# First attention: loads in a new order, keys and queries in two buffers, and a part of a weight split moved into the first experts

**Profile.** One profiled execution on the slowest core, in us unless ns is written; L12 is line 12 of the kernel. 1 busy time (PEld: TensorE's weight loads), 2 busy tenths in 40 slices (PEclk: granted clock), 3 DMA queues, 4 the chain that ended last, 5 costly groups with the idle time before them and its releaser, 6 DMA issues. The chain is left out here.

```text
span 359.1 us, 7510 instructions; the slowest of 8 cores (350.5 to 359.1 us)
## 1 busy us (share of the span) xinstructions
PE 316.7 (88%) x2874; PEld 255.7 (71%) x2874; DVE 262.6 (73%) x555; ACT 214.1 (60%) x367; POOL 142.3 (40%) x111
## 2 busy tenths in 40 slices
PE   0659969699999989899989999989699999999994
PEld 0448757567877768586877988868668787888883
DVE  2658676868768757845598939899468898777876
ACT  1555885555664644454485583845487778777770
POOL 2178887404655895442545675645000000000000
PEclk9999996789999999999999999999699999999998
DMA  3932142000000000000320321200025000700000
GB/s 65 276 116 61 41 168 75 0 4 0 2 0 1 2 1 0 0 3 0 119 60 9 111 62 60 62 4 0 2 33 205 0 2 3 204 32 29 0 1 31
DMA packets 7572, 16.55 MB, mean 46 GB/s; under 512 B 2016, under 2 KB 2656, under 8 KB 7536
## 3 DMA queue, kind: packets, MB, share of 16 engines
q1 hardware_dynamic: 5952, 11.80, 11.0%
q0 software_dynamic: 1152, 4.19, 3.7%
q10 hardware_dynamic: 432, 0.07, 0.1%
HBM read 15.50 MB, written 0.56 MB: 45 GB/s over the span
## 5 line engine op out<-in xcount | busy, mean ns | idle before, releaser
L955 POOL TENSOR_TENSOR e_hidden_lo<-e_hidden,e_hidden_hi 128x512 fp32r<-128x512 f32 x32 | 41.7, 1306 | 42.9 <-ACT e_hidden_hi L972 42.6
L1666 DVE TENSOR_TENSOR e_hidden_lo<-e_active,e_hidden_hi 128x512 fp32r<-128x512 f32 x64 | 43.6, 690 | 13.5 <-ACT e_hidden_hi L1626 11.4
L1635 ACT ACTIVATE e_active<-work,b_sb 128x512 f32<-128x512 f32 x48 | 32.8, 687 | 14.1 <-PE work L1781 13.0
L1037 DVE TENSOR_TENSOR e_raised<-e_up,e_gated 128x512 f32<-128x512 f32 (+1 forms) x34 | 23.4, 689 | 22.0 <-PE e_up L868 16.4
L972 ACT ACTIVATE e_hidden_hi<-e_hidden 128x512 fp32r<-128x512 f32 x34 | 21.3, 628 | 19.6 <-DVE e_hidden L1019 19.3
L982 ACT ACTIVATE e_gated<-e_gate 128x512 f32<-128x512 f32 (+1 forms) x34 | 20.2, 594 | 20.9 <-PE e_gate L868 20.8
L1626 ACT ACTIVATE e_hidden_hi<-e_active 128x512 fp32r<-128x512 f32 x48 | 29.8, 620 | 0.0
L1325 ACT ACTIVATE a_probs<-a_probs 128x1024 f32<-128x1024 f32 x8 | 8.5, 1061 | 22.5 <-DVE a_probs L1211 22.5
L1019 DVE TENSOR_TENSOR e_hidden<-e_spread,e_raised 128x512 f32<-128x512 f32 x32 | 21.8, 680 | 0.0
L1779 PE MATMUL work<-zT_hi,w_hi 128*128 128x512 f32 x48 | 19.5, 407 | 0.1
L464 POOL TENSOR_TENSOR a_probs<-a_probs,a_rden 128x1024 f32<-128x1024 f32 x8 | 15.2, 1902 | 11.2 <-DVE a_rden L545 11.2
(11 more groups left out here) (278 smaller groups left out, 993.9 us busy)
## 6 DMA issues: line engine op xcount, KB each, us to landing
a_staging<-in_w_moe POOLq DMA_DIRECT2D x8, 512.0 KB, 3.8
e_spread<-f_rows SPq DMA_DIRECT2D x16, 256.0 KB, 6.5
fa_q<-in_w_attn SPq DMA_DIRECT2D x4, 512.0 KB, 5.9
kept_staging<-in_w_moe SPq DMA_DIRECT2D x3, 640.0 KB, 5.9
a_staging<-in_w_moe SPq DMA_DIRECT2D x2, 640.0 KB, 5.8
out<-x_sb SPq DMA_DIRECT2D x2, 256.0 KB, 2.0
x_sb<-in_x SPq DMA_DIRECT2D x1, 384.0 KB, 9.1
ctxT_sb<-in_ctxT SPq DMA_DIRECT2D x1, 384.0 KB, 8.9
```

Source lines behind the costliest of these rows:

```text
L955: pool.tensor_tensor(hidden_lo[:, g % RING, :], hidden[:, g % RING, :], hidden_hi[:, g % RING, :].bitcast(F32), ALU.subtract).then_inc(hid ...
L1037: dve.tensor_tensor(raised[0:m, g % 2, :], up[0:m, g % 2, :], gated[0:m, g % 2, :], ALU.mult).then_inc(raised_ready, 1)
L1635: act.activation(active[:, q % 4, :], up_bank(q), ACT.Gelu, bias=s.b1[:, q:q + 1]).then_inc(active_ready, 1)
L1666: dve.tensor_tensor(lo, active[:, g % 4, :], hi.bitcast(F32), ALU.subtract).then_inc(lo_ready, 1)
```

**Old kernel.**

| | us |
|---|---|
| median of 3 timed runs | 359.08 (358.2 to 359.19) |
| profiled execution, its own time | 360.88 |
| span of the profile, slowest core (core 7) | 359.1 |
| spans of the 8 cores | 350.5 to 359.1 |
| busy in the span: PE / DVE / ACT / POOL | 316.7 / 262.6 / 214.1 / 142.3 |

**Task.**

```python
x = x + tanh(g_xattn[0]) * attention_0(ln(x), ctx)        # 16 heads of 8, with biases
x = x + tanh(g_ffn[0])   * experts_0(ln(x))               # 32 experts, top 8 of 4 of 8 groups, + a shared one
x = x + tanh(g_xattn[1]) * attention_1(ln(x), ctx, mask)  # 16 heads of 64
x = x + tanh(g_ffn[1])   * experts_1(ln(x))               # 8 experts, top 2

def attention_0(q, kv):
    qp, kp, vp = q @ Wq.T + bq, kv @ Wk.T + bk, kv @ Wv.T + bv
    scores = einsum('bhqd,bhkd->bhqk', heads(qp), heads(kp)) / sqrt(8)
    return join(einsum('bhqk,bhkd->bhqd', softmax(scores), heads(vp)))
```

**Modification.** In the first attention: the rest of `x` is issued only when the first two tiles of `x` have landed, and `v_in` and everything behind it when the rest of `x` has; the bias, the context and `v_in` get semaphores of their own; the order of the weight chunks in the load queue is new. `qm` and `ks` have two buffers, TensorE projects pair i+1 ahead of the second half's scores of pair i, and ScalarE copies its keys and queries right after the first exponential. ScalarE makes the high part of weight chunk 3 in the last pair instead of the third. Of the weights of the second attention only chunk 0 is split there; chunks 1 to 3 are split in `experts_0`, by quarters, and so are the last chunk's low parts. Chunk 3 is loaded there as well.

```diff
         zT = sb("zT", [P, N, 2 * P])
-        qm, ks = sb("qm", [P, 4, 4, S]), sb("ks", [P, 4, S])
+        qm, ks = sb("qm", [P, 2, 4, 4, S]), sb("ks", [P, 2, 4, S])
         vz = sb("vz", [P, 2, 2, 8, 2, 16])
...
         x_in = [sem(f"x_in_{k}") for k in range(2)]
-        loaded, loaded_too, rest_loaded, gates_loaded = sem("loaded"), sem("loaded_too"), sem("rest_loaded"), sem("gates_loaded")
+        loaded, rest_loaded, gates_loaded = sem("loaded"), sem("rest_loaded"), sem("gates_loaded")
+        ctx_loaded, v_loaded, bv_loaded = sem("ctx_loaded"), sem("v_loaded"), sem("bv_loaded")
         attn_loaded, attn_split = [sem("attn_loaded_even"), sem("attn_loaded_odd")], sem("attn_split")
...
         gates_in = [(s.gates[:, 0:2], a["g_xattn"].partition_broadcast(P)), (s.gates[:, 2:4], a["g_ffn"].partition_broadcast(P))]
-        then = [(s.ctxT[:, q_rows:], a["ctxT"][:, q_rows:]), (v_in[:, :], a["v_in"]), (bv[:, :], a["bv0"].partition_broadcast(P))]
         rest = [(pick[:, :], a["pick"]), (s.tri[:, :, :], a["tri"]),
...
                 sp.dma_start(dst, src).then_inc(loaded, 16)
+            sp.wait_ge(x_in[0], 16)
             sp.dma_start(s.x[:, 2:NT, :], a["x"][:, 2:NT, :]).then_inc(x_in[1], 16)
-            for dst, src in then:
-                sp.dma_start(dst, src).then_inc(loaded_too, 16)
-            for k in range(2):
-                sp.dma_start(attn_staging[:, k, :], a["w_attn"][:, k * 1024:(k + 1) * 1024]).then_inc(attn_loaded[k], 16)
+            sp.dma_start(s.ctxT[:, q_rows:], a["ctxT"][:, q_rows:]).then_inc(ctx_loaded, 16)
+            sp.dma_start(bv[:, :], a["bv0"].partition_broadcast(P)).then_inc(bv_loaded, 16)
+            sp.wait_ge(x_in[1], 16)
+            sp.dma_start(v_in[:, :], a["v_in"]).then_inc(v_loaded, 16)
+            sp.dma_start(attn_staging[:, 0, :], a["w_attn"][:, 0:1024]).then_inc(attn_loaded[0], 16)
+            sp.dma_start(staging[0][:, :], a["w_moe0"][:, 0:CHUNK0]).then_inc(w_loaded[0], 16)
             for dst, src in rest:
                 sp.dma_start(dst, src).then_inc(rest_loaded, 16)
-            for k in range(2):
-                sp.dma_start(staging[k][:, :], a["w_moe0"][:, k * CHUNK0:(k + 1) * CHUNK0]).then_inc(w_loaded[k], 16)
-            for k in range(2, 4):
-                sp.wait_ge(attn_split, k - 1)
-                sp.dma_start(attn_staging[:, k % 2, :], a["w_attn"][:, k * 1024:(k + 1) * 1024]).then_inc(attn_loaded[k % 2], 16)
-            for k in range(2, 5):
+            sp.dma_start(staging[1][:, :], a["w_moe0"][:, CHUNK0:2 * CHUNK0]).then_inc(w_loaded[1], 16)
+            sp.dma_start(attn_staging[:, 1, :], a["w_attn"][:, 1024:2048]).then_inc(attn_loaded[1], 16)
+            sp.wait_ge(w_split, 1)
+            sp.dma_start(staging[0][:, :], a["w_moe0"][:, 2 * CHUNK0:3 * CHUNK0]).then_inc(w_loaded[0], 16)
+            sp.wait_ge(attn_split, 1)
+            sp.dma_start(attn_staging[:, 0, :], a["w_attn"][:, 2048:3072]).then_inc(attn_loaded[0], 16)
+            for k in range(3, 5):
                 sp.wait_ge(w_split, k - 1)
...
 
-                pool.wait_ge(loaded_too, 16 * len(then))
+                pool.wait_ge(bv_loaded, 16)
                 pool.wait_ge(gates, 1)
...
                 pool.wait_ge(loaded, FIRST)
-                pool.wait_ge(loaded_too, 16 * len(then))
+                pool.wait_ge(ctx_loaded, 16)
                 pool.tensor_copy(s.cT_hi[:, :], s.ctxT[:, :])
...
                 normalize(i, 0)
-                if i < 2:
-                    attention_parts(i)
+                if i == 0:
+                    attention_parts(0)
                 if i == 2:
...
                 act.wait_ge(q_mm if k > 0 else k_mm, k + 1)
-                act.activation(ks[:, :, :], keys_of(k).rearrange("p (b j) -> p b j", b=4), ACT.Identity, bias=bk).then_inc(k_ready, 1)
+                act.activation(ks[:, k % 2, :, :], keys_of(k).rearrange("p (b j) -> p b j", b=4), ACT.Identity, bias=bk).then_inc(k_ready, 1)
 
...
                 for r in range(4):
-                    last = act.activation(qm[:, :, r, :], early[:, 0:2 * P].rearrange("p (b i) -> p b i", b=4),
+                    last = act.activation(qm[:, k % 2, :, r, :], early[:, 0:2 * P].rearrange("p (b i) -> p b i", b=4),
                                           ACT.Identity, bias=bq_masked[:, r:r + 1], scale=head_mask[:, r:r + 1])
...
                     keys(i + 1)
+                    queries(i + 1)
+                if i == N - 1:
+                    weights_high(i)
                 if i > 0:
                     keep_heads(i - 1, 0)
-                if i + 1 < N:
-                    queries(i + 1)
-                if i > 0:
                     keep_turned(i - 1, 1)
...
                     weights_high(i)
-                if i == N - 2:
-                    weights_high(N - 1)
             keep_heads(N - 2, 1)
...
             act.wait_ge(gates, 1)
-            for k in range(2):
-                act.wait_ge(attn_loaded[k], 32)
+            act.wait_ge(attn_loaded[0], 32)
+            act.wait_ge(attn_loaded[1], 16)
 
...
                             rows = slice(32 * g, 32 * g + 32)
-                            q = qm[rows, 2 * t + b, 2 * half:2 * half + 2, :].rearrange("p r i -> p (r i)")
-                            last = pe.matmul(scores[:, g, t, half, b, :], q, ks[rows, 2 * t + b, :], start=True, stop=True)
+                            q = qm[rows, i % 2, 2 * t + b, 2 * half:2 * half + 2, :].rearrange("p r i -> p (r i)")
+                            last = pe.matmul(scores[:, g, t, half, b, :], q, ks[rows, i % 2, 2 * t + b, :], start=True, stop=True)
                 last.then_inc(scores_mm, 1)
...
                     turn_z(3, turned[:, 1, 2 * P:4 * P]).then_inc(zT_mm, 1)
-                    pe.wait_ge(loaded_too, 16 * len(then))
                 if i > 0:
+                    if i == 1:
+                        pe.wait_ge(v_loaded, 16)
                     project_v(i - 1)
...
                     output(i - 2, 1)
+                if i == 0:
+                    pe.wait_ge(ctx_loaded, 16)
+                    pe.wait_ge(zT_ready, 2)
+                    pe.wait_ge(q_ready, 1)
+                elif i + 1 < N:
+                    pe.wait_ge(zT_ready, 3)
+                    pe.wait_ge(v_ready, i)
+                if i + 1 < N:
+                    project_qk(i + 1)
                 score(i, 1)
-                if i + 1 < N:
-                    pe.wait_ge(zT_ready, 2 if i == 0 else 3)
-                    if i > 0:
-                        pe.wait_ge(v_ready, i)
-                    project_qk(i + 1)
                 if i > 0:
...
         yT_ready, y_mm, x_new, attended_added = sem("yT_ready"), sem("y_mm"), sem("x_new"), sem("attended_added")
-        chunk_ready = sem("chunk_ready")
+        chunk_ready, attn_split, attn_loaded = sem("chunk_ready"), sem("attn_split"), sem("attn_loaded")
+        fourths = [(1, part) for part in range(4)] + [(2, part) for part in range(4)] + [(3, part) for part in range(4)]
         attn_staging = fa.q[:, :, :].rearrange("p (u c) t -> p u (c t)", u=2)
...
                     pe.wait_ge(last_lo_ready, g - STEPS + 3)
-                if g in (7, 12):
-                    pe.wait_ge(chunk_ready, 1 if g == 7 else 2)
+                if 7 <= g < C0 and g in (7, 9, 12, 14):
+                    pe.wait_ge(chunk_ready, {7: 1, 9: 2, 12: 3, 14: 4}[g])
                 if g == 0:
...
         def _(pool):
-            def weights_low(half):
-                c = slice(half * CHUNK0 // 2, (half + 1) * CHUNK0 // 2)
+            def weights_low(part):
+                c = slice(part * CHUNK0 // 4, (part + 1) * CHUNK0 // 4)
                 to = slice(4 * CHUNK0 + c.start, 4 * CHUNK0 + c.stop)
...
 
-            def attention_parts(k, half):
-                c = slice(half * 512, (half + 1) * 512)
+            def attention_parts(k, part):
+                c = slice(part * 256, (part + 1) * 256)
                 to = slice(k * 1024 + c.start, k * 1024 + c.stop)
+                if k == 3 and part == 0:
+                    pool.wait_ge(attn_loaded, 16)
                 pool.tensor_copy(s.attn_hi[:, to], attn_staging[:, k % 2, c])
                 pool.drain()
-                pool.tensor_tensor(s.attn_lo[:, to], attn_staging[:, k % 2, c], s.attn_hi[:, to].bitcast(F32), ALU.subtract)
+                pool.tensor_tensor(s.attn_lo[:, to], attn_staging[:, k % 2, c], s.attn_hi[:, to].bitcast(F32),
+                                   ALU.subtract).then_inc(attn_split, 1)
 
...
                                    ALU.subtract).then_inc(hidden_lo_ready, 1)
-                if g in (4, 6):
-                    weights_low(g // 2 - 2)
-                if 14 <= g < 18:
-                    attention_parts(2 + (g - 14) // 2, g % 2)
+                if 3 <= g < 7:
+                    weights_low(g - 3)
+                if g in (7, 8):
+                    attention_parts(*fourths[g - 7])
+                if 14 <= g < 24:
```

(6 more changed lines are left out.)

**Estimate beforehand.** No engine is full in the first attention; waits at the start, ahead of pair 1 and in the last pair bound it. Terms 2.5 + 1.7 + 0.8 + 2.3 + 1.0 = 8.3 us off 359.1 gave 351 us, range 347 to 356.

**Effect.** The kernel now needs 0.64% less time.

| | before | after |
|---|---|---|
| median of 10 runs, us | 359.87 | 357.12 |
| ratio to before (95% interval) | 1 | 0.9936 (0.9919 to 0.9952) |
| span, slowest core, us | 359.1 | 356.5 |
| median span of the 8 cores, us | 355.4 | 353.4 |

The change makes the kernel 0.64% faster by the ratio, 2.3 us of 359.87, where 8.3 us were forecast. (Some runs of several kernels here were disturbed and took up to 380 us; the ratios leave them out, so kernels are compared by their ratios.)

What follows compares the result with a forecast made beforehand.

Steps and rivals of the forecast that it cites:

- start, the rest of `x` earlier: Start of the first attention: first pair's scores shift only after all of x is normalized; x landing earlier gains 2.5 us.
- pair 1, second buffer: First attention, pair 1: its first scores wait for the second half's shift, not the queries' copies; gain 1.7 us.
- pairs 2 and 3: First attention: these gain less, TensorE and ScalarE being nearly full and the projection ahead of second-half scores; 0.8 us together.
- last pair, to the experts' start: First attention's end: moving ScalarE's weight chunk 3 takes about 2 us off the heads' path; gain 2.3 us.
- first experts: First experts: quarters remove TensorE's 1.1 us behind GpSimd, the added split fits GpSimd's idle time; gain 1.0 us.

**Why the prediction was wrong.**

The direction was right and the size was not: forecast were 351 us (347 to 356), and the kernel took 357.12. The gain that there is comes mainly from the second buffer of queries and keys: the stretch from pair 0's first maxima to pair 1's fell from 11.1 to 9.15 us, and with the buffers alone it was 9.05 and the kernel 0.39% faster, against 0.64% with the whole change. The main cause of its small size is that two other expected gains, in the last pair and in the first experts, were lost to a collision between VectorE and GpSimd that the forecast did not have: a small VectorE operation with two inputs in SBUF, or with one and a scalar, lasts until a running GpSimd operation ends. With GpSimd's two low parts of the last pair left out the time was 0.9866 of the kernel before (354.44 us), and with its last weight quarters in the experts moved by six steps 0.9878 (354.68 us), against 0.9936 with the change as it is (357.12 us). The third gain, at the start, did not come either: the first pair follows TensorE's first work and not the rest of `x`.

The terms one by one, forecast and then measured as differences of medians over the eight cores:

| term | forecast | measured |
|---|---|---|
| start, the rest of `x` earlier | 2.5 | 0.07 |
| pair 1, second buffer | 1.7 | 1.95 |
| pairs 2 and 3 | 0.8 | 0.68 |
| last pair, to the experts' start | 2.3 | -0.51 |
| first experts | 1.0 | -0.2 |
| sum | 8.3 | 2.0 (median span: 355.4 to 353.4) |

- **The start.** The step said that the first pair waits for all of `x` to be normalized, that the gain is what the rest of `x` lands earlier, and that this is 2.5 us. That path failed. The rest of `x` came 0.5 us earlier in the median over the cores (9.11 to 8.61 us), and pair 0's maxima at 14.01 instead of 14.08. The maxima start 6.44 to 6.47 us after TensorE's first work, which waits for the context, on seven of eight cores before and six after, and that first work did not move (7.52 and 7.54). The norm of the rest of `x` itself waited for ScalarE, which makes its root only behind the copies of the first queries (1.00 us of wait on the slowest core before). The size was read from that slowest core too, whose `x` came last of the eight (11.23 us). Without the two waits in the load queue the ratio to the kernel before was 0.9952 instead of 0.9936, no difference that the intervals show; the rest of `x` came at 9.50 there, 0.9 us later, and the maxima at 14.10.
- **Pair 1, and pairs 2 and 3.** That the scores of pair 1 would wait for the previous shift and no longer for the queries' copies is what happened: 1.95 us, where 1.7 were forecast (the rows that it was read from, 25.55 and 23.75, give 1.80). The small rest in pairs 2 and 3 came too.
- **The last pair.** The step said that moving ScalarE's chunk 3 off the path gives 2.3 us. On TensorE it did: the last half's scores start 4.0 us after that pair's first maxima instead of 6.5 (slowest cores), and ScalarE, which had waited for a load ahead of those chunks on every core, waits for none. But VectorE takes their maxima 10.0 us after its first ones instead of 9.8. In front of them stand the variance's additions, and one of these, of 4 numbers per partition, lasts 2.87 us, until GpSimd has finished a low part of 2.90 us. Before the change the variance came 1.9 us into that GpSimd operation and lost only 0.9 us to it; the step that failed is the tacit one that VectorE's work there would cost what it cost before. Shifting the GpSimd work did not help. Held back behind the variance it caught another operation (2.77 us). Held back behind the whole norm it met the routing (2.12 and 1.97 us where 0.41 and 0.43 are usual), and GpSimd's last division of probabilities, which the experts' first matmul follows by 6.2 to 7.2 us, ended no earlier (66.43 us, and 66.25 with the change as it is). Only without it did that division end at 62.98 and the experts start 3.7 us earlier.
- **The first experts.** The step said that the added split fits into GpSimd's idle time and that the quarters save 1.0 us. GpSimd had the time, and TensorE's wait for it (1.1 us) went away. But the quarters filled the gaps in which VectorE's variance used to run: five of its operations took 3.7 us together (0.98, 0.36, 0.72, 1.10 and 0.53, slowest core) instead of 1.8. TensorE waited 2.6 us for it, its granted clock averaged 0.83 over the next 10 us, and the stretch went from 82.4 to 82.6 us. With the last four quarters behind the norm it was 80.4: once the meeting is gone, the moved and quartered work is worth 2.0 us, twice the forecast.

The page 'SBUF — State Buffer' of the Trainium skill, section 'SBUF: two separate sides', states that VectorE and GpSimd share one pair of SBUF ports as an exclusive lock: whichever starts first, a GpSimd operation or a VectorE operation in a two-port mode or with two SBUF inputs (the latter only against a GpSimd operation that reads SBUF), holds it for the whole instruction, and the other is blocked. The trace agrees: the stretched operations have two SBUF inputs (or are SBUF-to-SBUF operations with a scalar), and those of 4 numbers end 0.02 to 0.03 us after GpSimd's. The maxima, which read PSUM, keep their 1.23 us beside a GpSimd operation, and so do the norm's statistics, with one SBUF input, their 0.28 us. In which mode the operations with a scalar ran no run shows.

The page 'TensorE: Matmul & The Clock Gate' of the Trainium skill, section 'What's actually happening', states that TensorE's default is the throttled clock of 1.2 GHz and that activity lifts it to 2.4. The trace agrees: matmuls of 512 columns took 0.39 us before the 2.6 us of idle time in the experts, starting 0.23 us apart, and 0.63 soon after it, 0.43 apart.

In the kernel without the two low parts 1.0 us of the gain went again in the experts, where one operation of the routing (128 numbers, two SBUF inputs) took 1.33 us instead of 0.29. It started 0.11 us after a GpSimd operation and ended 0.14 us after it, and TensorE waited 1.05 us for VectorE behind it. With the change as it is the same operation starts 0.08 us ahead of GpSimd's. The kernel with one low part held back had the same operation at 1.34 us and a wait of 1.04 us.

Left open: how much of the difference between the buffers alone and the whole change is real, as the intervals overlap, and which part of the change it comes from.

**What to carry to other kernels.**

Ahead of moving work onto GpSimd, or of moving anything in time, list the VectorE operations with two inputs in SBUF, or with one and a scalar, that will run beside each long GpSimd operation and stand on the path: each can last as long as the rest of the GpSimd operation, and the profile shows it as busy time, so compare durations within one line and total busy time at equal instruction counts. A GpSimd engine with idle time isn't free to use, and moving the collision isn't removing it. Read a term that rests on a load from all cores, not from the slowest one, and check on each that the load is what the next step waits for.

**What the runs showed of the hardware.**

- VectorE operations of 4 numbers per partition with two inputs in SBUF, 0.15 to 0.17 us alone, took as long as the GpSimd operation beside them still ran, up to 2.87 us, and ended 0.02 to 0.03 us after it in every case shown here; one that started as one GpSimd operation ended and just before the next took 0.15.
- An operation with one SBUF input and a scalar is caught too (int32, 2.77 us instead of 0.17). The norm's statistics, with one SBUF input and no scalar, are not: on the eight cores with the whole change, 130 of them ran wholly inside a GpSimd operation and took 0.24 to 0.30 us, no longer than alone.
- The operation that starts first keeps its time. GpSimd took 2.90 us for the low part that blocks VectorE, and 2.89 in the kernel before; one that started 0.08 us behind a VectorE operation of 0.29 us took 1.36 us instead of 1.29.
- The rest of `x`, 384 KB, landed between 7.07 and 11.23 us on the eight cores before, and between 8.10 and 10.63 after: a spread of 2.5 to 4 us between cores of the same run.
